# Attention and experts on one core: reciprocals of the softmax sums taken and spread one step later behind the context transfers, and the first heads' blocks projected and stored first

### What does this kernel compute?

```python
h = _layernorm(x) * (1 + ca) + sa
x = x + ga * attn(h)          # layernorm, qkv, softmax(q k / 4) v, out projection, residual
h = _layernorm(x) * (1 + cb) + sb
x = x + gb * ffn(h)

# attn
xn = (x - mu) / jnp.sqrt(var + EPS) * ln_gamma + ln_beta
qkv = jnp.einsum('bsh,oh->bso', xn, W_qkv) + b_qkv
probs = jax.nn.softmax(jnp.einsum('bhqd,bhkd->bhqk', q, k) / 4, axis=-1)
ctx = jnp.einsum('bhqk,bhkd->bhqd', probs, v)
out = jnp.einsum('bsh,oh->bso', ctx, W_out) + b_out
# ffn
probs = softmax(x @ gate_w.T + gate_b); _, topi = top_k(probs, 2)
for e in range(8):
    h = relu(relu(x @ w1[e] + b1[e]) @ w2[e] + b2[e]) @ w3[e] + b3[e]
    out = out + cw[..., e:e + 1] * h
```

### What was edited?

Three things change.

- Except for the last four, the reciprocals of a step are taken one step later, and spread and multiplied one step later. In each step SP issues the context transfers of the step before in front of the spread of reciprocals.
- The four blocks of Q and K are projected, copied, split and stored in the order 0, 2, 1, 3, so that the blocks with the first heads' Q and K come first. In the last chunk of batch 0, SP stores these two, waits for them and for all stores of the earlier chunks, loads K and then Q of the first group, and stores the other two blocks after the first three loads of Q.
- The engines that waited for all stores of batch 0 wait for the two semaphores on which these stores are now counted.

```diff
+QK_ORDER = (0, 2, 1, 3)
...
-        join_of = {join_step(q): q for q in range(JOINS)}
+        def late_by(q):
+
+            return 1 if q < JOINS - CHUNKS else 0
+
+        recip_of = {join_step(q) + 1 + late_by(q): q for q in range(JOINS)}
+        spread_of = {join_step(q) + 2 + late_by(q): q for q in range(JOINS)}
...
-            store_parts(CHUNKS - 1, 0)
-            sp.wait_ge(parts_out[0], 16 * 4 * CHUNKS)
+            def store_last(i, semaphore):
+                c, o = CHUNKS - 1, QK_ORDER[i]
+                sp.wait_ge(parts_ready[0], c * 4 + i + 1)
+                dst = (q_parts, k_parts)[o // KC][:, o % KC * P:(o % KC + 1) * P, c * CHUNK:(c + 1) * CHUNK]
+                sp.dma_start(dst.rearrange("r p s -> p r s"), parts[:, 0, o].bitcast(f32)).then_inc(semaphore, 16)
+
+            store_last(0, first_out)
+            store_last(1, first_out)
+            sp.wait_ge(parts_out[0], 16 * 4 * (CHUNKS - 1))
+            sp.wait_ge(first_out, 16 * 2)
             sp.wait_ge(fixed_done, 1)
+            load_k(0)
             load_q(0)
-            load_k(0)
             load_q(1)
             load_q(2)
+            store_last(2, parts_out[0])
+            store_last(3, parts_out[0])
             store_parts(CHUNKS - 1, 1)
+            sp.wait_ge(parts_out[0], 16 * (4 * CHUNKS - 2))
             sp.wait_ge(parts_out[1], 16 * 4 * CHUNKS)
             sp.wait_ge(k_ones, 1)
             load_k(1)
...
             for n in range(STEPS):
-                if n - 2 in join_of:
-                    spread_reciprocal(join_of[n - 2])
                 if n > 0:
                     move_context(n - 1)
+                if n in spread_of:
+                    spread_reciprocal(spread_of[n])
                 if n + 1 < STEPS:
                     load_m(n + 1)
...
-                    for o in range(4):
+                    for i, o in enumerate(QK_ORDER):
                         if not (first and b == 0):
 
-                            pe.wait_ge(part1_ready, c * (4 * B) + (4 * b + o - 3))
+                            pe.wait_ge(part1_ready, c * (4 * B) + (4 * b + i - 3))
...
-            for b in range(B):
-                act.wait_ge(parts_out[b], 16 * 4 * CHUNKS)
+            act.wait_ge(first_out, 16 * 2)
+            act.wait_ge(parts_out[0], 16 * (4 * CHUNKS - 2))
+            act.wait_ge(parts_out[1], 16 * 4 * CHUNKS)
...
-                if at >= 0 and at % FILLS == 20 and at // FILLS - 1 in join_of:
-                    reciprocal_of(join_of[at // FILLS - 1])
+                if at >= 0 and at % FILLS == 20 and at // FILLS in recip_of:
+                    reciprocal_of(recip_of[at // FILLS])
...
-            pool.wait_ge(parts_out[0], 16 * 4 * CHUNKS)
+            pool.wait_ge(first_out, 16 * 2)
+            pool.wait_ge(parts_out[0], 16 * (4 * CHUNKS - 2))
...
-                if n - 2 in join_of:
-                    join(join_of[n - 2])
+                if n in spread_of:
+                    join(spread_of[n])
```

More of the change, by code:

```diff
@@ L322, in build @@
         v_ready = sem("v_ready")
+        first_out = sem("first_out")
         parts_out = [sem(f"parts_out{b}") for b in range(B)]
@@ L938, in transposed, with projected @@
                                          bias=cs[:, C_LNB + k:C_LNB + k + 1]).then_inc(xn_ready, 1)
-            def projected(c, b, o, first):
-                act.wait_ge(qk_mm, c * (4 * B) + (4 * b + o + 1))
+            def projected(c, b, i, first):
+                o = QK_ORDER[i]
+                act.wait_ge(qk_mm, c * (4 * B) + (4 * b + i + 1))
                 if b == 1:
-                    act.wait_ge(parts_ready[0], c * 4 + (o + 1))
+                    act.wait_ge(parts_ready[0], c * 4 + (i + 1))
                 elif not first:
-                    act.wait_ge(parts_ready[1], c * 4 + (o - 3))
+                    act.wait_ge(parts_ready[1], c * 4 + (i - 3))
                 bias = cs[:, C_BQK + o:C_BQK + o + 1]
@@ L961, in pair @@
                         act.wait_ge(parts_out[b], c * (16 * 4))
-                    for o in range(4):
-                        projected(c, b, o, first)
+                    for i in range(4):
+                        projected(c, b, i, first)
                 if not last:
@@ L1171, in split @@
                 if b == 0:
-                    for o in range(4):
-                        dve.wait_ge(part1_ready, c * (4 * B) + (o + 1))
+                    for i, o in enumerate(QK_ORDER):
+                        dve.wait_ge(part1_ready, c * (4 * B) + (i + 1))
                         v.tensor_tensor(parts[:, b, o, 1, :], qk_f[:, o, :], parts[:, b, o, 0, :].bitcast(f32),
@@ L1493, in modulate, with leave @@
                 g.tensor_tensor(h, h, on_two(mod[:, b, M_SA], TILES), ALU.add).then_inc(h_ready, 1)
-            def leave(c, o):
-                pool.wait_ge(part1_ready, c * (4 * B) + (4 + o + 1))
+            def leave(c, i):
+                o = QK_ORDER[i]
+                pool.wait_ge(part1_ready, c * (4 * B) + (4 + i + 1))
                 g.tensor_tensor(parts[:, 1, o, 1, :], qk_f[:, o, :], parts[:, 1, o, 0, :].bitcast(f32),
@@ L1504, in pair @@
                         modulate(c + 1, b, c * B + (b + 1))
-                for o in range(4):
-                    leave(c, o)
+                for i in range(4):
+                    leave(c, i)
             pair(0, False)
```

### What did one profiled run look like?

How to read it: one execution, slowest core, us unless ns; L and a number is a source line. 1 busy time by engine, 2 the same in 40 slices (tenths; PEclk the granted TensorE clock), 3 DMA queues, 4 the chain that set the end, 5 groups by cost and what they waited for, 6 DMA issues and landing times. The chain is left out here.

```text
span 1942.3 us, 36527 instructions
## 1 busy us (share of the span) xinstructions
PE 1728.7 (89%) x14364; PEld 795.2 (41%) x14364; DVE 1618.5 (83%) x1997; ACT 1387.3 (71%) x2541; POOL 498.1 (26%) x564
## 2 busy tenths in 40 slices
PE   6884899999989999999999999999999641888985
PEld 3451333333333333333333333333333430777874
DVE  7867899999989999998999999999992573656664
ACT  4550488888878888887888888888889440555553
POOL 3441123212223111330000010000000177356555
PEclk8895699999989999999999999999999775999998
DMA  4548013442253342245303113100000134788884
GB/s 152 173 130 133 18 57 98 96 129 78 79 111 118 105 97 81 79 115 126 98 29 61 48 48 60 38 13 21 16 10 16 55 129 156 225 210 224 240 228 58
DMA packets 130357, 192.17 MB, mean 99 GB/s; under 512 B 21702, under 2 KB 98060, under 8 KB 125708
## 3 DMA queue, kind: packets, MB, share of 16 engines
q1 hardware_dynamic: 113708, 168.75, 31.3%
q0 software_dynamic: 16480, 21.11, 6.0%
HBM read 91.53 MB, written 93.29 MB: 95 GB/s over the span
## 5 line engine op out<-in xcount | busy, mean ns | idle before, releaser
L1253 DVE TENSOR_REDUCE small<-ps 128x2 f32<-128x1024 f32 x1024 | 1247.3, 1225 | 54.0 <-PE ps L705 49.3
L1001 ACT ACTIVATE t<-ps 128x512 f32<-128x512 f32 x1024 | 556.0, 595 | 96.9 <-PE ps L718 80.3
L1001 ACT ACTIVATE prob<-ps 128x512 f32<-128x512 f32 x1024 | 556.5, 597 | 76.9 <-PE ps L718 60.2
L718 PE MATMUL ps<-q,k 50*128 50x512 f32 x2048 | 535.9, 501 | 1.6 <-DMA q<-mrows 1.6
L705 PE MATMUL ps<-k,q 48*128 48x512 f32 x2048 | 443.0, 414 | 37.9 <-DVE small L1253 22.3
L718 PEld LDWEIGHTS ps<-q,k 50*128 50x128 f32 x2048 | 209.8, 184 | 433.4 <-ACT t L1001 201.8
L740 PE MATMUL ps<-t,vall 128*17 128x256 f32 x4096 | 323.6, 388 | 8.7 <-ACT t L982 8.7
L740 PE MATMUL ps<-prob,vall 128*17 128x256 f32 x4096 | 323.2, 388 | 0.6 <-ACT prob L1001 0.6
L705 PEld LDWEIGHTS ps<-k,q 48*128 48x128 f32 x2048 | 212.2, 193 | 58.1 <-DVE small L1253 41.2
L1536 POOL CAST mparts<-small 128x8 fp32r<-128x8 f32 x64 | 10.4, 191 | 840.0 <-DVE small L1260 840.0
L1634 POOL DMA_INDIRECT out<-ys,hs x92 | 150.3, 1633 | 138.7 <-DVE ys L1455 76.7
(11 more groups left out here) (186 smaller groups left out, 1484.3 us busy)
## 6 DMA issues: line engine op xcount, KB each, us to landing
sorted_rows<-pad_row SPq DMA_DIRECT2D x72, 520.0 KB, 6.7
wx<-w_parts SPq DMA_DIRECT2D x23, 1538.0 KB
q<-q_parts SPq DMA_DIRECT2D x192, 64.0 KB, 2.8
k<-k_parts SPq DMA_DIRECT2D x48, 256.0 KB, 9.4
hs<-sorted_rows SPq DMA_DIRECT2D x23, 520.0 KB, 4.2
q_parts<-parts SPq DMA_DIRECT2D x16, 512.0 KB, 5.7
k_parts<-parts SPq DMA_DIRECT2D x16, 512.0 KB, 7.2
raw<-w SPq DMA_DIRECT2D x24, 256.0 KB
```

The costliest lines, as they stand in the source:

```text
L718: mm(bank_of(i, j), k6[h, n // CHUNKS % 2, r, k * P:(k + 1) * P], q6[h, n % 3, r, :], start=True, stop=True).then_inc(st_mm[j], 1)
L1001: nc.scalar.activation(prob[k % 2][:, 2 * r + j, :], bank_of(i, j), ACT.Exp, scale=HD ** -0.5).then_inc(exp_done, 1)
L1253: v.tensor_reduce(mx[n % 2][:, t, r, :, kb], pair_of(i), AX.X, ALU.max).then_inc(max_done, 1)
```

### What were the times without the change?

| | |
|---|---|
| time before, median of 3 runs | 1940.72 us (1937.34 to 1941.83) |
| profiled execution: its own time / span | 1944.19 us / 1942.3 us |
| PE busy | 1728.7 us, 89% |
| DVE busy | 1618.5 us, 83% |
| ACT busy | 1387.3 us, 71% |
| POOL busy | 498.1 us, 26% |

### What was predicted before the run?

The prediction took TensorE to bound the attention, stopping only where VectorE stops. Two removed waits (15.6 us) and an earlier start (6 us) made 21.6 us off 1940.7, so 1919 us, range 1913 to 1926.

### Faster or slower?

Run time went down by 1.6%.

| | time, us | runs |
|---|---|---|
| before | 1945.41 (1928.01 to 1957.18) | 20 |
| changed | 1914.11 (1907.28 to 1942.43) | 20 |

The ratio is 0.9843, with a 95% interval of 0.9828 to 0.9858. That is 30.5 us of 1945.4, and between 27.6 and 33.5 us by the interval. Executions in a slow, disturbed state (two of the changed kernel, above 1938 us, and two of the kernel before beside the experiments, above 1968 us) are left out of the ratios, and of the means and ranges in the text. The time before is 4.7 us higher here than in the three runs that stand ahead of the prediction, so the gain is read from the ratio and not from 1914.1 against 1940.7.

What follows compares the result with a forecast made beforehand.

Steps and rivals of the forecast that it cites:

- TensorE is the bound and that VectorE's waits reach the end: Attention: TensorE, busy 41.73 of 42 us, stops only where VectorE, which must free its score banks, stops.
- both waits vanish with a later reciprocal and the transfers in front: Attention: VectorE's two waits for sums before a reciprocal, 10.5 us, should go, saving 15.6 us.
- The price of the two waits, 15.6 us: Attention: 329 and 337 matmuls against 409 per 42 us, lower clock included, cost 8.2 and 7.4 us.
- The 6 us at the start: Attention's start: loads at about 139, not 145.06, bring the first score to about 157.4 from 163.46, 6 us sooner.
- The strongest way to the other side: Attention: spread holds SP for late row maxima, 2 us in each of 12 steps, 24 us: 1943 us; slower: chance 0.02.

### Why was the prediction right on the way and short on the size?

**The main cause.** About two thirds of the gain, 20 to 22 of 30.5 us, come from two stops of VectorE that the change removes. In the kernel before, VectorE waited 5.35 and 5.19 us, in the first steps of two groups of heads, for sums that SP moved too late, since a spread of reciprocals, a load of K and the padding rows stood ahead of them in its queue. TensorE then starved and its granted clock fell to half: in the 10 us behind the first wait the clock averaged 0.58, and TensorE made 59 matmuls where it makes about 100. With the attention's part of the change alone the kernel took 0.9897 (0.9851 to 0.9943) of the time before, and no such wait was left. Twelve runs without the waits, of three kernels, were 21.8 us faster on average than nine runs of the kernel before beside them. The other third is the start, where the first score now comes 25 to 26 us behind the last chunk's first copy, after 34 us before: with that part alone the ratio was 0.9945 (0.9921 to 0.9970), and the product of the two is the measured 0.9843.

**That TensorE is the bound and that VectorE's waits reach the end: right.** The steps of the attention took 40.13 us, TensorE's busy time was 41.73 of 42 us, and every microsecond that a wait took from VectorE was lost and more. The prediction did not say why VectorE can't catch up afterwards: in the same quiet 42 us it is itself busy for 41.09, so it has less than 1 us in 42 to make up for a stop.

**That both waits vanish with a later reciprocal and the transfers in front: right, and more than was needed.** The prediction took the two together. With SP's order alone changed the ratio was 0.9888 (0.9839 to 0.9938), and 3 to 4 us lay between the last issue of sums and the reciprocal, their landing included; with the later step alone it was 0.9892 (0.9849 to 0.9936), with the transfers as late as ever. The later step gives the room, about 40 us; with it, the order adds nothing that can be seen.

**The price of the two waits, 15.6 us: too small, about 20 us on average.** This is one of the two terms of the sum that were mis-sized. The prediction counted missing matmuls in the one trace of before and found 8.2 and 7.4 us. That was right for that execution: the traces of the two kernels differ by 15.7 us at this place. But the stretch at the low clock behind such a wait is not fixed. Seven waits of 4.3 to 5.8 us in four traces cost from 6.4 to 14.1 us, 9.9 us on average, and the trace that the prediction read, with 8.5 and 7.2 us, lay below that. The two dearest come from an execution 12.2 us above the median of its kernel. The runs agree with about 20 us: 21.8 us, give or take 3.9, for both waits, and 9.0 us (4.5 to 13.4) for the second alone, from a kernel in which only that one was removed. A stop with a stretch at the low clock behind it has to be given with its spread, and one trace doesn't show that. What sets the length of the stretch was not found.

The Trainium skill, "TensorE: Matmul & The Clock Gate", Part 1, states that TensorE's clock has two levels, 1.2 and 2.4 GHz. It also states that the number of matmuls that a kernel makes at the low one before its clock rises is "run-variable", and warns not to fit to one count. The traces agree on both: windows read 0.50 while the clock is low and 1.00 once it is back, and the first step of the attention, in which the clock rises, took from 42.2 to 47.7 us. Behind a stop in mid-kernel the cost varied too, by a factor of two for waits of much the same length.

**The 6 us at the start: too small, about 8 us.** The prediction let the loads begin 6.3 us after the split of the second block and kept 18.4 us from there to the first score. In the changed kernel these were 4.7 and 17.5 us. Two stores of the last chunk instead of four stand ahead of the loads. From the first copy of the last chunk to the first score it took 33.7 to 34.1 us in all traces with the old start and 25.3 and 25.9 us in the two with the new one. So this term measured 8 to 8.5 us; the ratio of the kernel with the start alone, 0.9945 (0.9921 to 0.9970), stands for 5.8 to 15.4 us and could not tell 6 from 8. What the order of the loads (K ahead of Q) has of this was not taken apart from the smaller number of stores.

**The strongest way to the other side, the row maxima loaded late behind the spread: it did not happen.** TensorE's waits for the loads of the row maxima are 1.8 us in the whole changed kernel against 1.6 before. SP still reached them before ScalarE had copied the maxima: in a step with a spread it was done with transfers and spread at 550.5 us and the copy came at 558.2.

**The number.** 1919 us was forecast and 1914.1 measured, inside 1913 to 1926. That it lies inside is in part luck. The kernel before took 1945.4 us in the comparison and 1940.7 in the three runs that the forecast started from; the measured ratio applied to 1940.7 gives 1910.2 us, below the range. As a share, the forecast was 1919 / 1940.7 = 0.989 and the measured ratio is 0.9843 (0.9828 to 0.9858): a gain of 21.6 us was forecast and 30.5 measured. The direction and the mechanisms held, and both terms of the sum were low, 15.6 against about 20 and 6 against about 8. Together these two sizes are 28 us, inside the 27.6 to 33.5 us of the interval; their exact split is known only as well as the two ratios are.

**What the two profiles seem to say and do not.** Their spans differ by 36.9 us, more than the runs bear out. The first step of the attention took 4.0 us less in the changed one, but that step took 42.2 and 42.5 us in two of the eight traces of this study, one with the new start and one with the old, and 46.1 to 47.7 us in the other six, also with either start. It goes with the time until TensorE's clock rises: that came about 24 us behind the first step's maxima in the first trace of the kernel before, 15 us in the changed one and 28 us in the one that took 47.7 us, by windows of 5 us. The part behind the attention was 7.3 us shorter, but it took 450 to 458 us in these traces without any order by kernel. The projections were 2.0 us shorter up to the last chunk's first copy, and there, too, the traces lie from 127.4 to 129.6 us with either start.

### What carries over to other kernels?

- Where TensorE depends on another engine that has no time to spare, a short wait of that engine can cost more than its length: here waits of about 5 us cost 6 to 14 us, since the granted clock fell as well. Look in the trace for every wait of a few microseconds inside a steady loop, above all on the first step of a new outer iteration, where loads pile up in a shared queue, and take its value from several traces.
- If a result is needed only some steps later, try first to let its reader run one step later, and reorder the queues after that: here the delay had no cost that could be seen and gave a whole step of room, where the reordering left under 4 us.
- To start a stage sooner, find the smallest part of the output of the stage before that its first instruction reads, and make, store and wait for that part first. Before two single profiles are subtracted, compare their stages that the change cannot touch: here they differed by 13 us.

### What was not expected?

- In the kernel with the new start alone, after a wait of 4.62 us, TensorE ran at the low clock for all of the window from 570 to 580 us and past its end, though it was busy in all of it (10.00 of 10.00 us, 59 matmuls). How long the low clock lasted differed from execution to execution, and what decides it stays open.
- The kernels with the two waits scatter more: the runs of the kernel before went from 1928.0 to 1957.2 us in the main comparison and from 1939.0 to 1952.4 beside the experiments, those of the changed kernel from 1907.3 to 1919.3, and those of the three kernels without the waits and with the old start from 1920.0 to 1929.5. The varying price of the waits would do this; that it is the reason was not tested.
